# A post-norm transformer layer with an 8-bit gated feed-forward part on eight cores: gate and up by Strassen's seven products

### What is the reference?

```python
x = layernorm(x + attn(x))             # x: 4 x 2048 x 2048; 16 heads of 128, causal
x = layernorm(x + ffn(x))
def ffn(h):                            # weights are integers 0..255; I = 8192, H = 2048
    Wg = (gate_w - 128.0) * gate_scale[:, None]        # I x H
    Wu = (up_w - 128.0) * up_scale[:, None]            # I x H
    Wd = (down_w - 128.0) * down_scale[:, None]        # H x I
    return (silu(h @ Wg.T) * (h @ Wu.T)) @ Wd.T
def layernorm(x):                      # eps 1e-5, no gain
    return (x - mean(x)) / sqrt(var(x) + 1e-5)
```

### Which lines change?

Gate and up are computed for 256 hidden features at a time (a pair of chunks; 32 pairs). The weights of a pair are a matrix of 2x2 blocks: A11, A12, A21, A22 are the two feature chunks by the two halves of H. The tokens are split in two halves of 512 as well. Seven products of 8 matmuls each, for gate and for up, take the place of eight. VectorE makes the five sums and differences of weight blocks (from the 8-bit weights, 128x1024 each, ten in a pair), ScalarE casts the two plain blocks (four in a pair). The seven token operands XS1 to XS7 are made once by VectorE, at the end of the first layer norm. Products are summed in PSUM where signs allow; VectorE forms the rest in ten additions of 128x512 per pair (minus, plus), ScalarE makes four bank copies and four silus, and each of the four products `up * scale * silu(gate)` is one VectorE instruction that reads SBUF alone. The down projection goes by column chunks of 512 and uses eight banks in turn; GpSimd scales ACC in the last round and starts an accumulating DMA for the residual. The second layer norm keeps eight row buffers, shares its scaling among GpSimd, ScalarE and VectorE, and handles the last tile with bn_stats.

```diff
+STEPS = ("M4g", "M4u", "M2g", "M2u", "M5g", "M5u", "M3g", "M3u", "M1g", "M1u", "M7g", "M7u", "M6g", "M6u")
+NSTEP = len(STEPS)
+NSLOT = 9
+BANK_A = {"g": 2, "u": 3}
+BANK_B = {"g": 4, "u": 5}
+BANK_E = {"g": 0, "u": 1}
...
+COMBOS = ("C21g", "C21u", "Vg", "C12g", "Vu", "C12u", "C11g", "C11u", "C22g", "C22u")
+COPIES = ("S4g", "S4u", "Eg", "Eu")
+SILUS = ("C21", "C12", "C11", "C22")
...
+def down_groups(r):
+    if r < NROUND - 1:
+        return [(t, oc) for oc in range(4) for t in range(NQT)]
+    return [(t, oc) for oc in range(4) for t in range(4)] + [(t, oc) for t in range(4, NQT) for oc in range(4)]
...
+            def scale_acc(k, lo, hi):
+                for c in range(lo, hi):
+                    t = 2 * k + c // 4
...
+                    e.tensor_tensor(acc, acc, wide[:, (c % 4) * 512:(c % 4) * 512 + 512], OP.mult).then_inc(zm_ok, 1)
+            def residual(t):
+                e.wait_ge(zm_ok, 4 * t + 4)
+                e.dma_start(ACC[:, t * 2048:(t + 1) * 2048], xn_d.ap()[t],
+                            accum_op=OP.add).then_inc(xr_dma[t], 16)
...
+                scale_acc(k, 0, 4)
+                residual(2 * k)
+                scale_acc(k, 4, 8)
+                residual(2 * k + 1)
...
+            def raw_block(pr, step, w, which):
+                n = block_no(pr, step)
+                e.wait_ge(g_dma if w == "g" else u_dma, 16 * (pr + 1))
+                if n >= NSLOT:
+                    e.wait_ge(st_mm, n - NSLOT + 1)
+                elif n == 0:
+                    e.wait_ge(pj_mm, PROJ_GROUPS)
+                e.activation(slot[n % NSLOT], raw(w, which), AF.Identity, bias=c128[:]).then_inc(blk_a, 1)
...
+            def copy_bank(pr, name, step, dst, src):
+                e.wait_ge(st_mm, product_done(pr, step))
+                e.activation(dst, src, AF.Identity).then_inc(cp_ok, 1)
+            def silu(pr, name, dst, half):
+                e.wait_ge(cmb_ok, combo(pr, name + "g"))
+                ic = 2 * pr + half
+                e.activation(dst, dst, AF.Silu, scale=gsc_s[:, ic:ic + 1]).then_inc(silu_ok, 1)
...
+                copy_bank(pr, "S4g", "M4g", G0, bank("A", "g"))
+                if pr:
+                    e.wait_ge(h_ok, 4 * pr)
+                copy_bank(pr, "S4u", "M4u", U0, bank("A", "u"))
+                if k == 1:
+                    down_cast(4 * r)
+                elif k == 2:
+                    down_cast(4 * r + 1)
+                e.wait_ge(cmb_ok, combo(pr, "Vg"))
+                silu(pr, "C21", G1, 1)
+                silu(pr, "C12", G2, 0)
+                if pr + 1 < NPAIR:
+                    raw_block(pr + 1, "M4g", "g", "A22")
+                e.wait_ge(cmb_ok, combo(pr, "C21u"))
+                copy_bank(pr, "Eg", "M1g", G3, bank("E", "g"))
+                copy_bank(pr, "Eu", "M1u", U0, bank("E", "u"))
+                if pr + 1 < NPAIR:
+                    raw_block(pr + 1, "M4u", "u", "A22")
+                silu(pr, "C11", G0, 0)
+                if pr + 1 < NPAIR:
+                    raw_block(pr + 1, "M3g", "g", "A11")
+                silu(pr, "C22", G3, 1)
+                if pr + 1 < NPAIR:
+                    raw_block(pr + 1, "M3u", "u", "A11")
+                if k == 3:
+                    down_cast(4 * r + 2)
+                    down_cast(4 * r + 3)
...
+            def tokens(x, c0, c1):
+                return x.rearrange("p (c s) -> p c s", c=8)[:, :, c0:c1]
             def copy_xt(t):
...
+                c0 = (t % 4) * 128
+                lo = PX[0].rearrange("p (c s) -> p c s", c=8)
+                hi = PX[1].rearrange("p (c s) -> p c s", c=8)
+                e.wait_ge(tr_mm, 2 * t + 1)
+                if t < 4:
+                    e.tensor_scalar_mul(tokens(XS2, c0, c0 + 128), lo, -1.0).then_inc(xt_cp, 1)
+                    e.wait_ge(tr_mm, 2 * t + 2)
+                    e.tensor_copy(tokens(XS7, c0, c0 + 128), hi).then_inc(xt_cp, 1)
+                    e.wait_ge(xt_cp, 2 * t + 2)
+                    e.tensor_tensor(tokens(XS4[:], c0, c0 + 128), tokens(XS7, c0, c0 + 128),
+                                    tokens(XS2, c0, c0 + 128), OP.add).then_inc(xs4_ok, 1)
+                else:
+                    e.tensor_copy(tokens(XS3, c0, c0 + 128), lo).then_inc(xt_cp, 1)
+                    e.wait_ge(tr_mm, 2 * t + 2)
+                    e.tensor_scalar_mul(tokens(XS5, c0, c0 + 128), hi, -1.0).then_inc(xt_cp, 1)
...
+            def operands(c0, c1):
+                e.tensor_tensor(tokens(XS6, c0, c1), tokens(XS3, c0, c1), tokens(XS2, c0, c1),
+                                OP.subtract).then_inc(xop_ok, 1)
+                e.tensor_tensor(tokens(XS1, c0, c1), tokens(XS2, c0, c1), tokens(XS5, c0, c1),
+                                OP.add).then_inc(xop_ok, 1)
+                e.tensor_tensor(tokens(XS7, c0, c1), tokens(XS7, c0, c1), tokens(XS5, c0, c1),
+                                OP.subtract).then_inc(xop_ok, 1)
+                e.tensor_tensor(tokens(XS3, c0, c1), tokens(XS3, c0, c1), tokens(XS5, c0, c1),
+                                OP.add).then_inc(xop_ok, 1)
...
+            def total(pr, step, w, a, b):
+                n = block_no(pr, step)
+                e.wait_ge(g_dma if w == "g" else u_dma, 16 * (pr + 1))
+                if n >= NSLOT:
+                    e.wait_ge(st_mm, n - NSLOT + 1)
                 else:
                     e.wait_ge(pj_mm, PROJ_GROUPS)
-                e.tensor_scalar_add(wbf[2 * (ic % 2) + 1], stg4[ic % 2][:, 2048:4096],
-                                    -128.0).then_inc(u_cast, 1)
-            up_cast(0)
-            up_cast(1)
+                e.scalar_tensor_tensor(slot[n % NSLOT], raw(w, a), -256.0, raw(w, b),
+                                       OP.add, OP.add).then_inc(blk_v, 1)
+            def differ(pr, step, w, a, b):
+                n = block_no(pr, step)
+                e.wait_ge(g_dma if w == "g" else u_dma, 16 * (pr + 1))
+                e.wait_ge(st_mm, n - NSLOT + 1)
+                e.tensor_tensor(slot[n % NSLOT], raw(w, a), raw(w, b), OP.subtract).then_inc(blk_v, 1)
...
+            e.wait_ge(xt_cp, 2 * (NQT - 1))
+            operands(0, 384)
             copy_xt(NQT - 1)
-            for ic in range(NIC):
+            e.wait_ge(xt_cp, 2 * NQT)
+            operands(384, 512)
...
+            def minus(pr, name, out, a, b):
+                e.tensor_tensor(out, a, b, OP.subtract).then_inc(cmb_ok, 1)
+            def plus(pr, name, out, a, b):
+                e.tensor_tensor(out, a, b, OP.add).then_inc(cmb_ok, 1)
+            def hidden(pr, name, half, th, up, gate):
+                e.wait_ge(cmb_ok, combo(pr, name + "u"))
+                e.wait_ge(silu_ok, gated(pr, name))
+                ic = 2 * pr + half
                 k = ic % 8
-                e8 = ic // 8
-                if ic == 0:
-                    e.wait_ge(xs_dma[2], 32)
+                e.scalar_tensor_tensor(HB[:, k * 1024 + th * 512: k * 1024 + th * 512 + 512],
+                                       up, usc_s[:, ic:ic + 1], gate, OP.mult, OP.mult).then_inc(h_ok, 1)
+            def pair(pr):
+                nxt = pr + 1 < NPAIR
+                if pr == 0:
                     e.wait_ge(tr_mm, 2 * NQT)
...
+                    e.wait_ge(xb_ok, NQT)
+                    for i in range(3):
+                        e.wait_ge(xs_dma[i], 16 * len(range(i, NQT, 3)))
+                total(pr, "M1u", "u", "A11", "A22")
+                differ(pr, "M7g", "g", "A12", "A22")
+                e.wait_ge(cp_ok, copied(pr, "S4g"))
+                e.wait_ge(st_mm, product_done(pr, "M2g"))
+                minus(pr, "C21g", G1, G0, bank("B", "g"))
+                differ(pr, "M7u", "u", "A12", "A22")
+                e.wait_ge(cp_ok, copied(pr, "S4u"))
+                e.wait_ge(st_mm, product_done(pr, "M2u"))
+                minus(pr, "C21u", U1, U0, bank("B", "u"))
+                differ(pr, "M6g", "g", "A21", "A11")
+                differ(pr, "M6u", "u", "A21", "A11")
+                e.wait_ge(st_mm, product_done(pr, "M3g"))
+                e.wait_ge(cmb_ok, combo(pr, "C21g"))
+                plus(pr, "Vg", G2, bank("B", "g"), G1)
+                e.wait_ge(cmb_ok, combo(pr, "Vg"))
+                minus(pr, "C12g", G2, G2, bank("A", "g"))
+                e.wait_ge(st_mm, product_done(pr, "M3u"))
+                e.wait_ge(cmb_ok, combo(pr, "C21u"))
+                if pr:
+                    e.wait_ge(h_ok, 4 * pr)
+                plus(pr, "Vu", U2, bank("B", "u"), U1)
+                e.wait_ge(cmb_ok, combo(pr, "Vu"))
+                minus(pr, "C12u", U2, U2, bank("A", "u"))
+                hidden(pr, "C21", 1, 0, U1, G1)
+                hidden(pr, "C12", 0, 1, U2, G2)
+                if nxt:
+                    total(pr + 1, "M2g", "g", "A21", "A22")
+                    total(pr + 1, "M2u", "u", "A21", "A22")
+                e.wait_ge(st_mm, product_done(pr, "M7g"))
+                e.wait_ge(cp_ok, copied(pr, "Eg"))
```

(197 more changed lines are left out.)

387 lines of the change are left out of this document (174 added, 213 removed).

### What does the profiler show before the change?

The page is one execution under the profiler, slowest core; times in us unless marked ns, Lnnn a source line. Parts: engine busy times, 40 slices in busy tenths (PEclk is TensorE's granted clock), DMA queues, the critical chain, the costliest instruction groups (busy, mean ns, idle before and its releaser), DMA issues.

```text
span 2333.2 us, 33575 instructions; the slowest of 8 cores (2320.4 to 2333.2 us)
## 1 busy us (share of the span) xinstructions
PE 2217.3 (95%) x13024; PEld 1180.9 (51%) x13024; DVE 870.7 (37%) x1851; ACT 685.5 (29%) x790; POOL 89.2 (4%) x101
## 2 busy tenths in 40 slices
PE   3899999999999779999999999999999999999993
PEld 1567766776677434444444444444444444444441
DVE  0155555555555645323213213123123122134454
ACT  0243434343434321331230320420511411312323
POOL 2000000000000123100000000000000000000000
PEclk9999999999999889999999999999999999999997
DMA  9613122222131564320120110110200200201312
GB/s 170 90 19 55 19 38 37 38 37 38 19 55 20 84 152 154 135 73 19 37 63 10 55 55 1 58 52 1 82 28 7 79 24 19 73 19 55 110 53 108
DMA packets 40586, 130.47 MB, mean 56 GB/s; under 512 B 4208, under 2 KB 12400, under 8 KB 35056
## 3 DMA queue, kind: packets, MB, share of 16 engines
q0 software_dynamic: 19984, 68.16, 13.9%
q1 hardware_dynamic: 20448, 60.16, 8.1%
HBM read 153.48 MB, written 16.78 MB: 73 GB/s over the span
## 4 chain that ended last, share of the span: by engine, by line
PE 92%; DMA 2%; DVE 2%; issue 1%; ACT 1%; another core or an unknown queue 0%; POOL 0%; DVEq 0%; ACTq 0%; POOLq 0%
PE ps L784 38%; PE ps L843 15%; PE ps L631 10%; PE ps L657 9%; PE ps L772 5%; PE ps L645 5%; PE ps L699 3%; PE ps L674 3%; PE ps L741 3%; PE ps L829 2%; DMA AXa<-xkv 2%; DVE AZa L595 1%; ACT wst L433 1%; DVE AZa L600 0%; DMA wst<-wqk 0%
## 5 line engine op out<-in xcount | busy, mean ns | idle before, releaser
L784 PE MATMUL ps<-AZa,wst 128*128 128x512 bf16 x4096 | 885.5, 379 | 3.0 <-DVE AZa L514 3.0
L784 PEld LDWEIGHTS ps<-AZa,wst 128*128 128x128 bf16 x4096 | 400.6, 98 | 486.1 <-issue 3.3
L843 PE MATMUL ps<-AZa,AWa 128*128 128x512 bf16 x1792 | 391.8, 381 | 6.6 <-DVE AZa L595 6.6
L421 ACT ACTIVATE gsb<-ps,gsc_s 128x512 f32<-128x512 f32 x128 | 81.0, 683 | 933.2 <-PE ps L784 933.2
L562 DVE SCALAR_TENSOR_TENSOR AWa<-ps,usc_s,gsb 128x512 bf16<-128x512 f32 x128 | 90.2, 747 | 699.8 <-PE ps L784 699.8
L843 PEld LDWEIGHTS ps<-AZa,AWa 128*128 128x128 bf16 x1792 | 175.8, 98 | 221.3 <-issue 12.7
L631 PE MATMUL ps<-AXa,wst 128*128 128x512 bf16 x1024 | 239.0, 388 | 44.9 <-DMA AXa<-xkv 39.5
L657 PE MATMUL ps<-wst,AXa 128*128 128x256 bf16 x2048 | 233.4, 273 | 0.0
L657 PEld LDWEIGHTS ps<-wst,AXa 128*128 128x128 bf16 x2048 | 200.3, 98 | 29.8 <-issue 0.3
L587 DVE TENSOR_TENSOR AXa<-ps,AXa 128x512 f32<-128x512 f32 x192 | 130.5, 690 | 189.5 <-PE ps L843 167.2
L631 PEld LDWEIGHTS ps<-AXa,wst 128*128 128x128 bf16 x1024 | 101.7, 100 | 167.7 <-issue 55.5
(11 more groups left out here) (65 smaller groups left out, 1182.0 us busy)
## 6 DMA issues: line engine op xcount, KB each, us to landing
stg<-wgu SPq DMA_DIRECT2D x64, 512.0 KB, 3.6
wst<-wqk POOLq DMA_DIRECT2D x32, 512.0 KB, 6.2
stg<-wd SPq DMA_DIRECT2D x64, 256.0 KB, 2.6
AXa<-xkv POOLq DMA_DIRECT2D x16, 512.0 KB, 46.7
wst<-wv POOLq DMA_DIRECT2D x8, 1024.0 KB, 8.3
AXa<-wout POOLq DMA_DIRECT2D x8, 1024.0 KB, 31.4
AWa<-xq SPq DMA_DIRECT2D x8, 1024.0 KB, 6.0
xn<-AWa POOLq DMA_DIRECT2D x8, 1024.0 KB, 4.2
```

What stands on the lines that cost most here:

```text
L784: r = e.matmul(ps[bank + th][:], wbf[w][:, dc * 128:(dc + 1) * 128], XNT[:, dc * 1024 + th * 512: dc * 1024 + th * 512 + 512], start=(dc = ...
L843: r = e.matmul(ps[bank][:], HB[:, kk * 1024 + t * 128: kk * 1024 + t * 128 + 128], WD[:, kk * 2048 + b * 512: kk * 2048 + b * 512 + 512], ...
```

### How long did it take before?

| what | value |
|---|---|
| measured time | 2335.8 us median, 2334.57 us lowest |
| span of the profiled execution, slowest core | 2333.2 us |
| spans of the eight cores | 2320.4 to 2333.2 us |
| TensorE, busy | 2217.3 us (95%) |
| VectorE, busy | 870.7 us (37%) |
| ScalarE, busy | 685.5 us (29%) |
| GpSimd, busy | 89.2 us (4%) |
| gate and up matmuls (L784), busy | 885.5 us for 4,096 |
| mean granted TensorE clock, core 0 | 0.980 of full speed |

### Faster or slower?

Run time went down by 3.9%.

The changed kernel takes 2243.15 us, median, where the kernel before takes 2335.56 us: a ratio of 0.9605, 95% interval 0.9588 to 0.9622. Some executions of every kernel here were lengthened by a lower clock on one die; the ratios leave them out, and where a median of an experiment holds one, the time of its profiled, undisturbed execution is given.

The account below looks back on a forecast made before the run. TensorE was taken to bound the kernel at the gate and up matmuls. 2335.8 - 111 + 15 + 7 - 23 = 2224, and a few us for small waits: 2228 us, range 2205 to 2268.

Parts of the forecast that it names:

- the matmul count: Gate and up on TensorE: seven products need 3,584 matmuls in place of 4,096, 512 x 0.216 = 111 us less.
- VectorE keeps up in the steady state: Each pair: VectorE works 21.3 us of TensorE's 24.2, results due some 4 us after they can be made; no TensorE wait.
- the rival that weight sums and hand-overs would take more than TensorE's time: Each pair: VectorE takes 28 us, 122 us come back, about 2350 us; chances 0.05 within 2%, 0.02 slower.
- The first product after a down projection: After each of seven down projections it waits for the last addition to ACC: about +1 us each, +7.
- The end: Last down projection and second norm, 99 us before: VectorE about 65, then one tile's norm and store, some 9: -23 us.
- The beginning: After the first layer norm VectorE makes token operands, about 18 us, TensorE having 10 us of products to fill in: +15 us.
- small waits: A few us added to the sum of 2224, giving 2228 us.

### Why was the prediction right in its direction and 15 us too low?

The prediction was 2228 us, with a range of 2205 to 2268; the kernel took 2243. A pair below is 256 hidden features, and four pairs with one down projection are a round.

**The main cause of the gain is the matmul count.** Gate and up need 3,584 matmuls of 128x512 in place of 4,096, on the engine that bounds the kernel. The prediction priced that at 512 x 0.216 = 111 us. With the 512 matmuls put back into the changed kernel it took 2350.1 us, against 2243.15 with them gone: 107 us. That is 15 us more than the kernel before the change in the same comparison (2335.1 us; ratio 1.0067, interval 1.0047 to 1.0087). So the matmul count accounts for the whole gain of 92 us, and everything else in the change costs 15 us net. This step held.

**VectorE keeps up in the steady state.** The prediction put VectorE's work in a pair at 21.3 us of TensorE's 24.2, with each result ready about 4 us before it is due; what was left of the 4 us was not measured. The trace has 22.1 us (weight sums at 1.22 us in place of the 1.15 worked out), and no wait of TensorE in rounds two to seven except behind the down projections. The work fits as forecast; the rival that weight sums and hand-overs would take more than TensorE's time did not happen.

**The first product after a down projection** was to wait about 1 us, seven times. It waits 0.94 us each time, 6.6 us. This held.

**The end** was to be 23 us shorter, since the second norm keeps eight row buffers and only one tile is left at the end. It is 98.7 - 77.2 = 21.5 us shorter. This held, though its own terms (65 us for VectorE and 9 behind it, of 99) come to 25 and not to 23; the trace has 67.8 and 9.4. A part is given away there too: GpSimd scales four finished tiles, and four of VectorE's additions with both inputs in SBUF take 2.0 us beside them in place of 0.69. As VectorE is busy almost without a gap there, an estimate of that loss is 4 x 1.3 = 5 us; no run tried it.

**The beginning was mis-sized.** The prediction took the f32 pace, about 18 us for the token operands, and +15 us. The instructions are bf16 in and out: 1.75 us for 3,072 elements, 0.57 ns each, where the f32 row has 2,292 / 2,048 = 1.12. All eight take 9.8 us; the first pair takes 32.1 us in place of 24.2, where the kernel before lost 2 us at the same place to a wait and a transpose: +6 us, 9 less than forecast. The wait in it is 5.0 us, for the last transposed tile, which VectorE copies only behind four of the operand instructions. The Trainium skill, VectorE: DVE Perf Modes, section Rules for kernel authors, has dense bf16 SBUF operands run tensor_tensor at twice the pace; these traces agree, with half the time per element.

**The step that failed is a term that the sum did not have: GpSimd beside VectorE in the last round.** The prediction counted VectorE's and TensorE's work and let GpSimd's 32 multiplications of ACC by the down scale, and its eight residual DMAs, run beside them for nothing. In the trace VectorE's weight sums take 4.1 to 4.3 us in the mean there in place of 1.22, its SBUF-only hidden products 3.0 in place of 0.75, and its instructions that read PSUM 0.68 as ever. TensorE waits 19.8 us in four waits, its granted clock falls to 0.63 to 0.74 of full speed (between its levels of 2.4 and 1.2 GHz) in the stretches that hold the waits, and the four pairs take 123.9 us in place of 96.7: 27 us lost. With the multiplications left out that round took 97.9 us and the kernel 2215.75; with them moved, all work done, into the down projection before, where VectorE reads one operand from PSUM, 97.4 us and 2214.6 (2218.0 in the median). Both runs kept the eight accumulating DMAs in that round, and neither has the multiplications beside VectorE's SBUF-only instructions. That shows the cause: GpSimd's multiplications hold up those VectorE instructions that read SBUF alone. The Trainium skill, SBUF — State Buffer, section Who interferes with whom, states the rule: a VectorE instruction with two SBUF inputs contends with a GpSimd instruction that reads SBUF, one with at most one SBUF input outside the two-port modes does not. These traces agree on both sides, with 1.22 us grown to 4 us and 0.69 us unchanged.

**How much is lost depends on GpSimd's DMAs.** The first explanation after the result was that the multiplications alone cost the 27 us. That fell: with the DMAs left out and the multiplications kept, the weight sums took 2.0 us, the round 104.1, and the kernel 2224.35. The DMAs alone cost 1 us, the multiplications alone 7, both together 27. The changed kernel's own trace agrees: beside the first four multiplications, before any DMA of GpSimd's in that round, two weight sums take 1.8 and 2.2 us; from the first DMA on they take about 6 each. With plain DMAs of the same size issued by SyncE beside the multiplications the weight sums stayed at 2.0 us and the kernel took 2222.84, so the bytes moved are not it. With the DMAs taken out and only GpSimd's wait in front of them kept, the kernel took 2222.26 us, but the trace shows no pause between the batches, so the pause was not tried. Between GpSimd's own issue, the pause with it, and the accumulating form with its longer DMA work the runs don't decide.

The forecast terms thus sum to: -111 as forecast, +6 for +15, +7 as forecast, -21.5 for -23, +27 for nothing, and nothing for the few us of small waits: -92.5, and the spans differ by 2333.2 - 2241.4 = 91.8 us. That the total is only 15 us off is in part luck: the start, forecast 9 us too dear, and the 4 us set aside for small waits hid almost half of the 27 that were missing.

### What carries over to other kernels?

When a change loads VectorE close to TensorE's pace, look at what GpSimd does in every stretch, not only in the steady one: the profile's busy share says nothing of it, but a group whose mean is above its usual value (here 1.30 us over the whole span, 1.22 in the steady rounds) does. Put GpSimd's work that reads SBUF beside VectorE instructions that read one operand from PSUM, as in the down projection here. Fewer matmuls paid in full in the steady rounds here with 22.1 us of VectorE work in 24.2 us of TensorE's; so look at what leaves VectorE less than that. Price the added instructions by a row of the same type, bf16 by bf16.

### What did the runs show of the hardware that was not expected?

GpSimd's multiplications and VectorE's SBUF-only instructions take turns as long as GpSimd issues no DMA: with the DMAs left out, 1.9 us for each multiplication in place of 1.3, and 2.0 us for a weight sum in place of 1.22. With a DMA of its own behind every four multiplications, GpSimd runs at 1.3 us and VectorE is held for a batch, about 6 us. The loss of the two together (27 us) is more than three times the sum of each alone (7 + 1).

A stall of TensorE costs more than its length: 19.8 us of waits in the last round came with 27.2 us of delay, the rest at a lower granted clock (0.63 to 0.92 in the stretches from 2060 to 2116 us). The eight matmuls behind the longest wait took 3.57 us; eight behind a wait of 0.3 us in the kernel without the residual's DMAs took 1.89.
